# A graph network's node chain rebuilt: seven lanes, 98 chunks, one table less, and a relu moved to the last gather

**Trace summary.** One profiled execution on the slowest core, in us unless ns is written; L12 is line 12 of the kernel. 1 busy time (PEld: TensorE's weight loads), 2 busy tenths in 40 slices (PEclk: granted clock), 3 DMA queues, 4 the chain that ended last, 5 costly groups with the idle time before them and its releaser, 6 DMA issues. The chain is left out here.

```text
span 4815.7 us, 93407 instructions
## 1 busy us (share of the span) xinstructions
PE 4081.1 (85%) x29228; PEld 3477.2 (72%) x29228; DVE 3578.2 (74%) x10929; ACT 2815.6 (58%) x6796; POOL 2603.4 (54%) x2460
## 2 busy tenths in 40 slices
PE   2699999999999799899879969867879868869997
PEld 1588888888888555567647746646779868769996
DVE  6688888888888444467648749966758849859997
ACT  0366666666666355557637739976744313337776
POOL 0577777777300000076457646617768657547774
PEclk7899999999999799999989979968999979889999
DMA  2555567777644233345424425533336524422221
GB/s 64 163 165 170 172 204 253 245 244 259 210 170 173 92 99 96 89 125 149 128 68 123 120 71 142 145 108 88 99 108 170 152 76 132 125 61 69 70 72 51
DMA packets 688408, 640.71 MB, mean 133 GB/s; under 512 B 78182, under 2 KB 533305, under 8 KB 686976
## 3 DMA queue, kind: packets, MB, share of 16 engines
q1 hardware_dynamic: 604816, 483.69, 31.7%
q0 software_dynamic: 83184, 152.34, 12.2%
HBM read 274.06 MB, written 364.47 MB: 133 GB/s over the span
## 5 line engine op out<-in xcount | busy, mean ns | idle before, releaser
L1043 POOL DMA_INDIRECT work<-table,grow x1372 | 1548.0, 1128 | 1697.3 <-SPq L353 1159.3
L363 PE MATMUL bank<-ident,work 128*128 128x128 f32 x7128 | 1022.1, 282 | 315.4 <-ACT work L1576 50.0
L363 PEld LDWEIGHTS bank<-ident,work 128*128 128x128 f32 x7128 | 831.0, 145 | 408.8 <-issue 111.5
L900 ACT ACTIVATE work<-bank 128x512 f32<-128x512 f32 x1000 | 571.3, 595 | 285.0 <-PE bank L363 164.9
L374 PEld LDWEIGHTS bank<-gS,work 128*128 128x128 f32 x3576 | 465.9, 200 | 136.4 <-ACT work L898 52.0
L374 PE MATMUL bank<-gS,work 128*128 128x128 f32 x3576 | 512.6, 289 | 55.0 <-ACT work L898 30.1
L955 DVE TENSOR_SCALAR work<-work,mv,rs 128x128 f32<-128x128 f32 x1600 | 453.4, 358 | 1.8
L793 POOL DMA_INDIRECT work<-in_x,work x392 | 387.9, 990 | 122.3 <-issue 109.9
L368 PEld LDWEIGHTS bank<-ident,work 128*128 128x128 f32 x2548 | 324.8, 152 | 176.9 <-issue 143.7
L1054 DVE TENSOR_TENSOR_SCAN work<-same,work 128x512 f32<-128x512 uint8 x343 | 435.3, 1269 | 5.0 <-SPq L353 4.1
L1496 DVE TENSOR_TENSOR_SCAN work<-same,work,bank 128x512 f32<-128x512 uint8 x258 | 329.0, 1275 | 127.4 <-PE bank L368 89.4
(11 more groups left out here) (324 smaller groups left out, 8386.2 us busy)
## 6 DMA issues: line engine op xcount, KB each, us to landing
table<-work SPq DMA_DIRECT2D x1043, 256.0 KB, 2.5
work<-table SPq DMA_DIRECT2D x245, 256.0 KB
work<-own SPq DMA_DIRECT2D x147, 256.0 KB, 2.8
work<-in_x SPq DMA_DIRECT2D x105, 256.0 KB, 3.6
out<-work SPq DMA_DIRECT2D x100, 256.0 KB
own<-work SPq DMA_DIRECT2D x98, 256.0 KB
work<-table,grow POOLq DMA_INDIRECT x1372, 3.3
work<-in_dst_all SPq DMA_DIRECT2D x8, 1568.5 KB, 7.6
```

The source lines that it names most:

```text
L363: ins = nc.tensor.transpose(dst[:, j * P:(j + 1) * P], src[:, j * P:(j + 1) * P], ident[:, :])
L900: ins = nc.scalar.activation(d[buf][l], bank[l][:, :], ACT.Copy)
L1043: pool.indirect_dma_start(rows(into)[:, j, :], None, table[number], bass.IndirectOffsetOnAxis(ap=grow[:, t, col:col + 1], axis=0))\
```

**Starting point.**

| what | value |
|---|---|
| time, median of 3 | 4806.46 us (4797.1 to 4811.13) |
| the profiled execution | 4817.51 us, its span 4815.7 us |
| mean granted clock of TensorE | 0.927 of full speed |
| PE busy | 4081.1 us (85%) |
| DVE busy | 3578.2 us (74%) |
| ACT busy | 2815.6 us (58%) |
| POOL busy | 2603.4 us (54%) |

**Computes.**

```python
x = layernorm(x + L0(x))   # L0: relu(x @ W1a + max_of_messages @ W1b + b1) @ W2 + b2
x = layernorm(x + L1(x))   # L1: three attention layers over edges and self loops, each followed by relu
x = layernorm(x + L2(x))   # L2: concat([mean of x[src] over edges, x]) @ weight.T + bias
h = relu(gat_conv(x, ..., W1, ..., b1)); h = relu(gat_conv(h, ..., W2, ..., b2))
x = layernorm(x + gat_conv(h, ..., W3, ..., b3))   # L3: 4 heads, the last conv takes their mean
```

**Patch.**

- Chunks: 98 instead of 100 (50,000 rows need 97.7), in rounds of seven lanes instead of five; the last round can be partly empty, and peeled code handles it. The order of the steps comes from offsets per step instead of sums of durations.
- The layer's table x7 = relu(. + vb2) is no longer computed and stored. The last gather reads the table before that, table6, and a new ScalarE step `er` in the last layer applies bias and relu to the turned rows. The edge rows that gat4_1 stores are stored without the relu too, in a new part of table6, and the row numbers for that gather are computed by two VectorE operations.
- t7's relu output goes straight into r7, since x7's turn back is not needed: t8 and x7 are gone.
- Layer 2 uses Wx + identity as its matrix, so the residual addition y2 is gone, and the statistics and the normalization read the bank itself.
- p5, p6 and xo share buffers with xs0, xs1 and xs2. Stores count on two semaphores per lane (early and late), and ScalarE and VectorE wait on them directly instead of on a signal that SyncE passed on.

```diff
-DL = 5
-NCH = -(-N // (CH * DL)) * DL
+DL = 7
+NCH = -(-N // CH)
 GC = 7
 GS = GC * CH
 NG = -(-E // GS)
 ECH = NG * GC
 NP, EP = NCH * CH, ECH * CH
-DIT = NCH // DL
+NRP = -(-NP // P)
+DIT = -(-NCH // DL)
...
-    "tensor:t0:8 scalar:f0:9 tensor:m0:12 scalar:f1:9 tensor:r0:15 vector:y0:13 "
-    "vector:st0:15 vector:var0:10 scalar:sd0:6 vector:rs0:8 vector:out0:17 sync:z:0 "
-    "tensor:t1:8 scalar:f0b:9 tensor:r1:13 sync:stored:0 scalar:xs0:10 tensor:t2:8 scalar:f1b:9 tensor:r2:13 scalar:xs1:10 sync:xs0:0 "
-    "tensor:t3:8 scalar:f0c:9 tensor:r3:13 scalar:xs2:10 sync:xs1:0 vector:ya:13 vector:y1:13 sync:xs2:0 "
-    "vector:st1:15 vector:var1:10 scalar:sd1:6 vector:rs1:8 vector:out1:17 sync:x4:0 "
-    "tensor:t4:8 scalar:f1c:9 tensor:r4:15 vector:y2:13 vector:st2:15 vector:var2:10 scalar:sd2:6 vector:rs2:8 vector:out2:17 "
-    "tensor:t5:8 scalar:f0d:9 tensor:r5:13 scalar:p5:10 tensor:t6:8 scalar:f1d:9 tensor:r6:13 scalar:p6:10 sync:p5:0 "
-    "tensor:t7:8 scalar:f0e:9 tensor:t8:8 scalar:x7:10 sync:p6:0 tensor:r7:15 sync:x7:0 vector:y3:13 "
-    "vector:st3:15 vector:var3:10 scalar:sd3:6 vector:rs3:8 vector:out3:17 sync:xo:0").split()]
-DENSE_ROUND = 589
+    "tensor:t0:35 scalar:f0:12 tensor:m0:59 scalar:f1:73 tensor:r0:106 vector:y0:97 vector:st0:110 vector:var0:127 "
+    "scalar:sd0:129 vector:rs0:151 vector:out0:162 sync:z:0 tensor:t1:201 scalar:f0b:163 tensor:r1:221 scalar:xs0:203 "
+    "tensor:t2:238 scalar:f1b:220 tensor:r2:243 scalar:xs1:240 sync:xs0:100 tensor:t3:277 scalar:f0c:261 tensor:r3:296 "
+    "scalar:xs2:272 sync:xs1:276 vector:ya:298 vector:y1:317 sync:xs2:158 vector:st1:328 vector:var1:345 scalar:sd1:346 "
+    "vector:rs1:350 vector:out1:357 sync:x4:295 tensor:t4:394 scalar:f1c:382 tensor:r4:415 vector:st2:409 vector:var2:422 "
+    "scalar:sd2:413 vector:rs2:444 vector:out2:448 tensor:t5:487 scalar:f0d:474 tensor:r5:499 scalar:p5:488 tensor:t6:506 "
+    "scalar:f1d:503 tensor:r6:541 scalar:p6:522 sync:p5:504 tensor:t7:559 scalar:f0e:538 sync:p6:644 tensor:r7:601 "
+    "vector:y3:598 vector:st3:603 vector:var3:618 scalar:sd3:637 vector:rs3:636 vector:out3:650 sync:xo:659").split()]
+DENSE_ROUND = 898
 
 
 def dense_schedule(engine):
+
+
     steps = []
     for lane in range(DL):
-        time = lane * DENSE_ROUND // DL
-        for eng, name, takes in DENSE_STEPS:
+        for eng, name, offset in DENSE_STEPS:
             if eng == engine:
+                time = lane * DENSE_ROUND // DL + int(offset)
...
-        "ga:pool:-205 sp:dve:-33 pr:pe:32 ea:dve:80 sc:pe:119 rt:pe:148 ra:act:208",
+        "ga:pool:-205 sp:dve:-33 pr:pe:32 er:act:72 ea:dve:80 sc:pe:119 rt:pe:148 ra:act:208",
...
-        node_row = dram("node_row", [NP, 2], I32)
-        table = [None] + [dram(f"table{i}", [TAB, P]) for i in range(1, 8)]
+        node_row = dram("node_row", [NRP * P, 2], I32)
+        table = [None] + [dram(f"table{i}", [TAB, P]) for i in range(1, 6)] + [dram("table6", [TAB + EP, P])]
+        table.append(table[6])
...
-        names = "z f0 f1 y x1 xs0 xs1 xs2 x4 p5 p6 x7 xo".split()
+        names = "z f0 f1 y x1 xs0 xs1 xs2 x4".split()
...
-        d["x5"] = d["x1"]
+        d.update({"x5": d["x1"], "p5": d["xs0"], "p6": d["xs1"], "xo": d["xs2"]})
...
-            if engine == "sync":
-                names_ = ["stored"]
...
-        s_zo = lane_sems("dense_store", DL)
+        s_early, s_late = lane_sems("early_store", DL), lane_sems("late_store", DL)
+        EARLY, LATE = ["xs0", "xs1", "xs2", "x4"], ["p5", "p6", "xo"]
...
+            def there(it, lane):
+                return it * DL + lane < NCH
+
             for _, late, lane, name in schedule:
                 if not late:
                     step(name, 0, lane)
-            with eng.Fori(0, DIT - 1) as i:
+            with eng.Fori(0, DIT - 2) as i:
                 for _, late, lane, name in schedule:
                     step(name, i if late else i + 1, lane)
             for _, late, lane, name in schedule:
-                if late:
+                if late or there(DIT - 1, lane):
+                    step(name, DIT - 2 if late else DIT - 1, lane)
+            for _, late, lane, name in schedule:
+                if late and there(DIT - 1, lane):
...
                    step(name, DIT - 1, lane)
...
-                       "p5": ("p5", table[5]), "p6": ("p6", table[6]), "x7": ("x7", table[7]), "xo": ("out3", out)}
+                       "p5": ("p5", table[5]), "p6": ("p6", table[6]), "xo": ("out3", out)}
 
             def step(name, it, l):
-                if name == "stored":
-                    sp.wait_ge(s_zo[l], it * (16 * 8) + 16)
-                    sp.sem_inc(D["stored"].sems[l], 1)
...
-                    sp.dma_start(chunk_rows(target, it, l), d[name][l]).then_inc(s_zo[l], 16)
+                    sp.dma_start(chunk_rows(target, it, l), d[name][l]).then_inc((s_early if name in EARLY else s_late)[l], 16)
...
-                     "t5": ("x5", "out2"), "t6": ("p5", "p5"), "t7": ("p6", "p6"), "t8": ("f0", "f0e")}
+                     "t5": ("x5", "out2"), "t6": ("p5", "p5"), "t7": ("p6", "p6")}
 
             products = {"r0": ("f1", "f1", "W2", "b2"), "r1": ("f0", "f0b", "gS0", None), "r2": ("f1", "f1b", "gS1", None),
-                        "r3": ("f0", "f0c", "gS2", None), "r4": ("f1", "f1c", "Wx", "l2"), "r5": ("f0", "f0d", "V1", None),
-                        "r6": ("f1", "f1d", "V2", None), "r7": ("f0", "x7", "V3m", "b3")}
+                        "r3": ("f0", "f0c", "gS2", None), "r4": ("f1", "f1c", "Wxi", "l2"), "r5": ("f0", "f0d", "V1", None),
+                        "r6": ("f1", "f1d", "V2", None), "r7": ("f0", "f0e", "V3m", "b3")}
...
-                     "f1d": ("t6", "f1", "vb1"), "p6": ("r6", "p6", None), "f0e": ("t7", "f0", "vb2"), "x7": ("t8", "x7", None)}
+                     "f1d": ("t6", "f1", "vb1"), "p6": ("r6", "p6", None), "f0e": ("t7", "f0", "vb2")}
...
-                        D["stored"].wait(act, it, l)
+                        act.wait_ge(s_late[l], it * (16 * len(LATE)) + 16)
+                    if name == "p5":
+                        act.wait_ge(s_early[l], it * (16 * len(EARLY)) + (16 * len(EARLY) + 16))
...
-                if name in ("y0", "y2", "y3"):
-                    ready, res = {"y0": ("r0", "z"), "y2": ("r4", "x4"), "y3": ("r7", "x5")}[name]
+                if name in ("y0", "y3"):
+                    ready, res = {"y0": ("r0", "z"), "y3": ("r7", "x5")}[name]
...
-                        D["out1" if name == "y2" else "out2"].wait(dve, it, l)
+                        D["out2"].wait(dve, it, l)
...
-                    D["y" + name[2:]].wait(dve, it, l)
+                    D["r4" if name == "st2" else "y" + name[2:]].wait(dve, it, l)
+                    of = bank[l][:, :] if name == "st2" else y
                     for j in range(TILES):
-                        ins = v.bn_stats(st[:, l, j, :], y[:, j * P:(j + 1) * P])
+                        ins = v.bn_stats(st[:, l, j, :], of[:, j * P:(j + 1) * P])
...
-                        D["stored"].wait(dve, it, l)
+                        dve.wait_ge(s_early[l], it * (16 * len(EARLY)) + 16)
+                    if n == 3:
+                        dve.wait_ge(s_early[l], it * (16 * len(EARLY)) + (16 * len(EARLY) + 16))
+                    of, to = bank[l][:, :] if n == 2 else y, d[normed[n]][l]
                     for j in range(TILES):
-                        ins = v.tensor_scalar(d[normed[n]][l][:, j * P:(j + 1) * P], y[:, j * P:(j + 1) * P],
+                        ins = v.tensor_scalar(to[:, j * P:(j + 1) * P], of[:, j * P:(j + 1) * P],
...
-            sp.dma_start(slot_rows(table[TARGET[layer]], chunk_at(layer, i), NP), rows(buf(layer, "O" if "O" in BUFS[layer] else "H", i)))\
+            sp.dma_start(slot_rows(table[TARGET[layer]], chunk_at(layer, i), TAB if layer == "gat4_1" else NP), rows(buf(layer, "O" if "O" in BUFS[layer] else "H", i)))\
...
-                pool.indirect_dma_start(rows(into)[:, j, :], None, table[number],
-                                        bass.IndirectOffsetOnAxis(ap=grow[:, t, col:col + 1], axis=0))\
+                where = grow7[:, t:t + 1] if layer == "heads" else grow[:, t, col:col + 1]
+                pool.indirect_dma_start(rows(into)[:, j, :], None, table[number][0:TAB + EP if layer == "heads" else TAB, :],
...
+                    if layer == "gat4_0":
+                        pe.wait_ge(S["rl"].sem, S["rl"].done(layer, i))
+                        ins = rows4(buf(layer, "R", i), mats["V2"], bank[6])
+                    else:
+                        pe.wait_ge(S["cs"].sem, S["cs"].done(layer, i))
+                        ins = transpose4(buf(layer, "V", i), bank[6 + i % 2])
...
+                link(dve, v.tensor_scalar(grow7[:, :], grow[:, :, 0], float(NP), float(EP), ALU.is_ge, ALU.mult))
+                link(dve, v.tensor_tensor(grow7[:, :], grow7[:, :], grow[:, :, 0], ALU.add))
...
+                    if layer == "gat4_1":
```

(70 more changed lines are left out.)

**Outcome.** New time over old: 0.9755, so faster.

| what | before | after |
|---|---|---|
| time, median of 4 | 4808.8 us (4797.1 to 4822.13) | 4688.52 us (4685.19 to 4703.55) |
| the profiled execution | 4817.51 us, span 4815.7 us | 4685.71 us, span 4683.9 us |
| mean granted clock | 0.927 | 0.929 |

The ratio is 0.9755, with a 95% interval from 0.9721 to 0.9789: faster by some 118 us. The two traces lie 132 us apart, more than the medians (120), since the profiled execution of before was one of its slower ones.

A forecast was written before the change was run, and what follows sets the result against it. The prediction took TensorE to bound the node stage, which was to fall from 1463 to 1349 us (minus 114); with plus 4 in the last layer, 4806 - 114 + 4 = 4696 us, range 4660 to 4742.

The forecast's parts named there:

- Seven lanes give a round of some 92 us for the same chain; I expect about two thirds of the wait to go.: Node stage: five lanes' 71 us round makes late answers stall everything; seven lanes cut 0.6 to 0.85 us waiting a chunk.
- TensorE busy for 13.0 us a chunk: Node stage: TensorE's busy time, 13.44 us a chunk before, falls to 13.0 when t8 gives back 0.44 us.
- The four turns of t8 at 0.44 us a chunk: Node stage: a small TensorE instruction costs about 0.11 us, so removing t8's four gives back 0.44 us a chunk.
- The tail of 69 us behind the last chunk's first product: End of node stage: from the last chunk's first product to the end of its statistics, 69 us before and after.
- The last layer, plus 4 us for the relu moved there: Last layer: each of 49 chunks gets a ScalarE relu of some 0.68 us, lengthening the path from gather to score: plus 4.
- The other layers cancel: Outside node stage and last layer: the previous layer's shorter path and two small setup operations cancel.
- No price for reading the bank: Layer 2's statistics and normalization: reading the bank adds nothing, since additions take 681 ns from it against 682 from memory.
- The way to a slower kernel, stores held back by SyncE's order: Node stage: SyncE waits for unready chunks, delaying early stores; 14.9 us a chunk, about 4865 us; chance of slower 0.04.

**Why the time was forecast right, and the reason for it was not.**

The forecast was 4696 us; 4688.52 us was measured. That the total fits is in part luck, as the terms below show.

**The main cause of the outcome is the new order of the steps.** Four kernels that all keep the rest of the change (98 chunks, no t8, x7 and y2, the direct store waits) form a square of order and lanes. With the steps ordered by sums of durations, as the kernel before does it, seven lanes took 4816.59 us (ratio 0.9995, interval 0.9979 to 1.0011) and five lanes 4849.88 (1.0063): nothing gained. With the new offsets seven lanes took 4688.52 us (0.9755) and five 4698.89 (0.9778). The order is worth 2.4 to 2.9% and the lanes 0.2 to 0.7%. Every engine works through a fixed list. With sums of durations two products a chunk stand one turning step behind the turn that they depend on, closer than ScalarE's move takes (0.4 us of work against 0.6 to 0.68 us), and two more steps wait for VectorE, one of them by way of ScalarE: four waits, 1.4 us a chunk. With the new offsets next to nothing but the loop turns stops TensorE. The old kernel with all its work in an order of the new kind was not run, so what the order alone would bring there is not shown.

**"Seven lanes give a round of some 92 us for the same chain; I expect about two thirds of the wait to go."** This is the step that failed. The lanes don't do it: five lanes with the new offsets took 4698.89 us, 10 us more than seven, and seven with the old kind of order gained nothing. Nor did two thirds go: TensorE's stand went from 0.88 us a chunk to 0.57, about a third. The arithmetic of a long chain in a short round looked sound, but the waits found are between neighbouring steps of TensorE and one step of ScalarE or VectorE, or behind a turn of the loop, and the profile of before named both kinds: in 840 us TensorE waited 46 and 34 times for at most 0.3 us each, and 12 times for up to 3.7 us, once a loop turn.

**TensorE busy for 13.0 us a chunk.** The forecast took 13.44 us less 0.44 for t8's turns. It came to 12.66 us. The 13.44 was too high to begin with: it is the busy time of 900 us divided by the 63 first products in them, but that stretch ends 10 us after the last chunk's first product. Between the first and the last first product the trace of before has 13.20 us busy and 0.88 us of stand. Busy time was also taken as a fixed amount of work, and kernels with the same instructions show 13.07 us with seven lanes in the order by sums of durations and 12.60 with the new offsets and two rounds in each loop turn, so part of what the profile shows as busy goes with the waiting. The Trainium skill's page "Perfetto Trace Analysis", in the section "Summary: the profiler window per engine type", says that TensorE's recorded end is an estimate; whether that is the reason for the different busy times no run here shows. The two errors, busy too high and stand too low (0.2 us forecast, 0.57 measured), cancelled to a distance of 13.2 us a chunk, and 13.23 was measured.

**The four turns of t8 at 0.44 us a chunk.** With four turns issued twice the kernel took 4722.03 us, 34 us more, 0.30 us a chunk in the pitch and 0.34 by the time. The mechanism, a stage bound by TensorE's work, is right for the changed kernel, and the size is a quarter to a half too high.

**The tail of 69 us behind the last chunk's first product.** It was taken over unchanged and is 49 us: 20 us that the sum doesn't have. It is 49 to 54 us in all eight kernels with 98 chunks, with five lanes in the order by sums of durations too (51), so neither the lanes nor the offsets make it shorter; which part of the rest does is open.

**The last layer, plus 4 us for the relu moved there.** From the end of gat4_1 to its own end it grew from 568 us to 575, in one trace each; eight kernels with the moved relu lie between 570 and 576. So it costs a few us. **The other layers cancel.** gat4_0 and gat4_1 together came from 708 to 701 us. Two layers with no change in them moved by plus 12 (first) and minus 10 us (gat2_0), so single layers of single traces are not good to better than that.

**No price for reading the bank.** The normalization takes 402 ns from the bank against 363 from memory, the statistics 285 against 274: 0.2 us a chunk on VectorE, against the 0.68 us that the dropped addition gave back.

**The way to a slower kernel, stores held back by SyncE's order.** In the changed kernel an engine of the chain waits for a store once, ScalarE at 269 us for 1.3 us; nothing else of it shows. The price named for it was a little off: by the forecast's own terms 14.9 us a chunk makes 4862 us, not 4865.

The 131 us that the stage lost between the two traces then read so: 28 us are two chunks of 14.08, 20 us the shorter tail, and 97 x 0.85 = 82 us the shorter distance. Of the 0.85 us a chunk, 0.54 are less busy time and 0.31 less stand. In the stand, TensorE's waits of under 0.9 us fell from 48 us in all to 7, and its stops behind loop turns rose from 36 us to 46: fewer turns, but longer stops. Of the busy time about 29 us are t8's turns (0.30 us); the other 23 or so belong to no instruction that was taken out. What y2, x7 and the direct store waits give in this is not shown: they were never put back alone in an order made for them. That the order of before did better (14.08 us) than the order by sums of durations with less work (14.51 with seven lanes, 14.72 with five) fits the distances: before had a turning step and a product between t0 and m0, and with three steps gone from the sums the rest moved together until one turning step was left. So before had two short waits a chunk, of 0.25 and 0.34 us, and that order four.

**What to carry to other kernels.**

When engines walk fixed, interleaved lists, look at the engine that bounds the stage for many short waits, and compare the work that lies between a step and its consumer with the answer's time; adding lanes does little for that: two more took 33 us off in the bad order, the new order took 115 to 137 off at the same lanes. Whoever adds or removes a step must order anew: a turning step and its copy put back in a bad place cost some 175 us, four times the turns' work, while the same amount of TensorE's work without a new wait cost 34. And a right total is no proof of its terms: before trusting "seven lanes did it", change the lanes alone.

**What the hardware showed that was not expected.**

Behind each of the 11 jumps back of the hardware loop VectorE stood still for 3.1 to 5.4 us, with nothing that it waits for in the profile, and TensorE for 3.0 to 6.1 us behind it; where the loop ended instead of jumping, VectorE's gap was 0.5 us. This is nearly all that is left of TensorE's stand in the changed kernel (46 of 55 us). With two rounds in a turn five jumps are left, with 23 us of VectorE's stops instead of 44, and the kernel took 4667.07 us. It isn't the same everywhere: in the kernel with seven lanes and the steps ordered by sums of durations VectorE's gaps behind the jumps are 1.1 to 1.7 us, and in the kernel before, with 18 jumps, they are 2.3 to 4.6 us. The Trainium skill's page "Advanced Engine Details and Errata", in the section "Control Flow Timing", gives about 108 ns for a compare-and-branch; VectorE's 12 branches are recorded here with 55 to 72 ns. What has to be counted is the 3.1 to 5.4 us until the first work behind it.

The traces of DMA show what goes on in that time. These are the instruction queues' lines of the changed kernel, first for 10.5 us around one jump, then for the 1030 us of the loop, and last for 715 us of the loop of the kernel with two rounds in a turn (packets, MB, share of 16 engines):

```profile
q14 instruction: 3, 0.02, 0.7%
```

```profile
q14 instruction: 72, 0.59, 0.2%
```

```profile
q8 instruction: 53, 0.87, 0.6%
q14 instruction: 63, 0.52, 0.3%
```

Behind each of the 11 jumps three packets of 8 KB, once four, start on queue 14 within 10 us. The first starts 1.2 to 3.5 us behind the branch, and each of VectorE's stops is 1.9 to 2.1 us longer than that: 3.08 us of stop with 1.2, 5.40 with 3.5. Behind the twelfth branch none starts for 8 us. Queue 8, with packets of 16 KB, is silent in the changed kernel's loop, where TensorE stops only for VectorE; with two rounds in a turn it runs all through the loop, and there TensorE stops by itself. So the stop goes with the loading of instructions, most likely of those at the loop's start; no run changed the loading alone.
